# Late expert loads issued behind attention two, the layer norm's mean through a TensorE product, attention one's transposes three banks deep

**Trace summary.** One profiled execution on the slowest core, in us unless ns is written; L12 is line 12 of the kernel. 1 busy time (PEld: TensorE's weight loads), 2 busy tenths in 40 slices (PEclk: granted clock), 3 DMA queues, 4 the chain that ended last, 5 costly groups with the idle time before them and its releaser, 6 DMA issues.

```text
span 184.2 us, 3866 instructions; the slowest of 8 cores (179.3 to 184.2 us)
## 1 busy us (share of the span) xinstructions
PE 176.3 (96%) x1566; PEld 138.4 (75%) x1566; DVE 120.6 (65%) x336; ACT 92.4 (50%) x144; POOL 40.0 (22%) x45
## 2 busy tenths in 40 slices
PE   7999999999999999999999999999989598999994
PEld 7788785587777898988979778778878473326993
DVE  0576887699999978838924385965693348698000
ACT  4473665198958677855734236435996300002220
POOL 0007988558920430000500020010000001100000
PEclk9999999999999999999999999999999969999999
DMA  6999999200000894999539997078443439000000
GB/s 156 229 300 331 310 338 233 89 2 5 0 0 0 183 252 101 280 226 308 189 87 242 292 266 229 7 164 173 110 121 117 117 84 340 1 0 4 0 4 12
DMA packets 16786, 27.17 MB, mean 148 GB/s; under 512 B 863, under 2 KB 12049, under 8 KB 16386
## 3 DMA queue, kind: packets, MB, share of 16 engines
q1 hardware_dynamic: 16266, 26.59, 51.3%
q10 hardware_dynamic: 504, 0.35, 0.9%
HBM read 26.88 MB, written 0.06 MB: 146 GB/s over the span
## 4 chain that ended last, share of the span: by engine, by line
PE 89%; DVE 5%; issue 2%; ACT 2%; POOL 0%
PE psum L710 15%; PE psum L811 10%; PE psum L760 9%; PE psum L1091 6%; PE psum L1065 6%; PE psum L824 5%; PE psum L993 5%; PE psum L1007 4%; PE psum L774 3%; PE psum L889 3%; PE psum L903 3%; PE psum L692 3%; PE psum L722 3%; PE psum L841 2%; PE psum L733 2%
## 5 line engine op out<-in xcount | busy, mean ns | idle before, releaser
L811 PE MATMUL psum<-probsT,v 125*128 125x224 f32 x96 | 22.7, 363 | 0.1
L463 POOL TENSOR_TENSOR k_r<-k_var,minus_half 125x4 f32<-125x4 f32 x12 | 14.1, 1174 | 19.7 <-DVE k_var L1192 19.6
L811 PEld LDWEIGHTS psum<-probsT,v 125*128 125x128 f32 x96 | 16.3, 190 | 1.7 <-issue 0.9
L760 PE MATMUL psum<-kT_hi_lo,qT_hi 128*112 128x500 f32 x48 | 17.0, 404 | 0.3 <-issue 0.2
L587 ACT COPY probsT<-psum 125x448 f32<-125x448 f32 x17 | 9.0, 531 | 15.6 <-PE psum L824 15.5
L710 PE MATMUL psum<-w_hi,ctx_hi 128*125 128x512 f32 x40 | 16.7, 417 | 0.0
L1236 DVE CUSTOM_DVE_ANT_0 probs<-psum,mask 112x500 f32<-112x500 f32 x24 | 15.8, 674 | 1.4 <-issue 1.4
L710 PE MATMUL psum<-w_lo,ctx_hi 128*125 128x512 f32 x40 | 15.8, 395 | 0.0
L710 PE MATMUL psum<-w_hi,ctx_lo 128*125 128x512 f32 x40 | 15.8, 394 | 0.0
L824 PEld LDWEIGHTS psum<-ident,probs 112*125 112x125 f32 x96 | 14.0, 189 | 0.5
L549 ACT ACTIVATE k_sq<-k_tok 125x512 f32<-125x512 f32 x12 | 7.6, 633 | 13.2 <-DVE k_tok L1173 13.2
(11 more groups left out here) (243 smaller groups left out, 391.0 us busy)
## 6 DMA issues: line engine op xcount, KB each, us to landing
e_w<-in_e_w SPq DMA_DIRECT2D x10, 512.0 KB, 5.8
e_w<-in_e_w SPq DMA_DIRECT2D x6, 768.0 KB, 12.6
wq<-in_L_Wq SPq DMA_DIRECT2D x1, 2048.0 KB, 14.5
wo<-in_L_Wo SPq DMA_DIRECT2D x4, 512.0 KB, 7.6
e_b<-in_e_b SPq DMA_DIRECT2D x2, 748.0 KB, 8.3
e_w<-in_e_w SPq DMA_DIRECT2D x2, 640.0 KB, 12.7
ctx_raw<-in_ctxT SPq DMA_DIRECT2D x5, 250.0 KB, 8.4
w_raw<-in_w_kv SPq DMA_DIRECT2D x4, 256.0 KB, 5.9
```

What stands on the lines that cost most here:

```text
L463: pool.tensor_tensor(r, kvar[:, c % SLOTS, :], mhalf[:CH, 0:NKV], ALU.pow).then_inc(kr_ready, 1)
L760: mm = pe.matmul(ps[m % 3][:TT, 0:SB], qq[:, 2 * u:2 * u + 2, :].rearrange("p h s -> p (h s)"), kT[:, u // 2, part, n * SB:(n + 1) * SB], ...
L811: mm = pe.matmul(ps[6 + gk % 2][:, 0:QG], V[:CH, c, gk * HD:(gk + 1) * HD], pT[:, r % 2, cc, :], start=c == 0, stop=c == NC - 1)
```

**Starting point.**

| what | value |
|---|---|
| time, median of 3 runs (lowest to highest) | 186.57 us (185.36 to 186.86) |
| the profiled execution's own time | 186.06 us |
| its span, on the slowest core (core 3) | 184.2 us |
| PE busy | 176.3 us, 96% of the span |
| DVE busy | 120.6 us, 65% |
| ACT busy | 92.4 us, 50% |
| share of the chain that ended last | PE 89%, DVE 5%, issue 2%, ACT 2% |

**Reference program.**

```python
# layer 0: cross attention, 16 heads of 128, 4 key heads, 56 queries, 1500 keys, H = 256
scores = einsum('bhsd,bhed->bhse', rmsnorm(q), rmsnorm(k)) * 128 ** -0.5 + mask
x = x + tanh(g) * (einsum('bhse,bhed->bhsd', softmax(scores), v) @ Wo)      # "attention one"
x = x + tanh(g) * h_bitlinear(silu(gate) * up, w_down)                      # ternary weights
# layer 1: cross attention, 16 heads of 16, the same 1500 keys                "attention two"
delta = rs * (ctx @ Wo.T + bo)
mu, var = mean(delta), mean((delta - mu) ** 2)
delta = (delta - mu) / sqrt(var + 1e-5) * ln_gamma + ln_beta
x = x + tanh(g) * delta
# layer 1: mixture of 32 routed experts (top 6) and 2 shared ones, 256 -> 176 -> 256
logits = layernorm(x) @ router_w + router_b
y = sum over experts of gate_e * (relu(layernorm(x) @ w1_e + b1_e) @ w2_e + b2_e)
```

**Change tried.**

- Loads: the six transfers of the last three expert blocks are all issued once the last value product of attention two is done.
- Layer norm: the token's mean is no longer subtracted on VectorE. The accumulated sum of each half is scaled by the reciprocal root on ScalarE, a TensorE product with a constant matrix (-1/256 where two partitions hold the same token) puts minus the mean into the PSUM bank, and a second product with the identity adds `e_x_centred` to it, where there was a transposition.
- Attention one: the transposed probabilities go through three banks and three buffers, so three pairs are under way; all six blocks of scores of heads 2 and 3 are computed in a row ahead of the transposes. The third bank held small sums, which move to bank 7, and one buffer moves to the place of attention two's outputs.

```diff
+TSETS = 3
+T_BANKS = (4, 5, 3)
@@ SyncE
-            for i in range(2 * (NB - EARLY)):
-                if i >= NB - EARLY:
-                    sp.wait_ge(pv1_done, NC)
-                elif i:
-                    sp.wait_ge(s1_done, 3 * i + 2)
-                load_w1(EARLY + i // 2, i % 2)
+            sp.wait_ge(pv1_done, NC)
+            for b in range(EARLY, NB):
+                for k in range(2):
+                    load_w1(b, k)
@@ ScalarE
-                    act.copy(pT[:, r % 2], probs_columns(r)).then_inc(pt_copied, 1)
+                    act.copy(pT[r % TSETS], probs_columns(r)).then_inc(pt_copied, 1)
...
+            act.wait_ge(sums_ready, 1)
+            act.wait_ge(rstd_ready, 4)
+            act.mul(dsum3[:, :], dsum[:, :], rstd3[:, 0:1]).then_inc(sums_scaled, 1)
@@ TensorE, attention one
                 for r in range(PAIRS):
-                    if r >= 2:
-                        product(r - 2)
-                    if r >= 2:
-
-                        wait_copied(r - 2)
+                    if r >= TSETS:
+                        product(r - TSETS)
+                        wait_copied(r - TSETS)
...
-                    if r == (1 if gk == NKV - 1 else 0):
-                        between()
-                product(PAIRS - 2)
-                if gk >= 2:
-                    pe.wait_ge(o_copied, gk - 1)
+                    if r == 0 and gk == 0:
+                        scores(4 * NSB - 1)
+                    if r == TSETS - 1 and gk == NKV - 1:
+                        heads_out(range(HPG))
+                for r in range(PAIRS - TSETS, PAIRS - 1):
+                    product(r)
                 product(PAIRS - 1).then_inc(o_done, 1)
...
-                for n in range(2 * NSB - 1):
+                for n in range(2 * NSB - (gk == 1)):
                     scores(gk * 2 * NSB + n)
@@ TensorE, layer norm
+            pe.wait_ge(pairs_set, 1)
+            pe.wait_ge(sums_scaled, 1)
+            pe.matmul(ps[4][:, 0:P], dsum3[:, :].broadcast_to([P, P]), pair_mean[:, :], start=True, stop=False)
             pe.wait_ge(xn_ready, 4)
-            pe.transpose(ps[4][:, 0:P], xs[:, :], ident[:, :]).then_inc(xt_done, 1)
+            pe.matmul(ps[4][:, 0:P], xs[:, :], ident[:, :], start=False, stop=True).then_inc(xt_done, 1)
@@ VectorE, beside attention two
+                    ch.link(dve.tensor_tensor(dc[:, 0:TP], ident[:, 0:TP], ident[:, TP:], ALU.add))
+                    dve.tensor_scalar(pair_mean.rearrange("p (k s) -> p k s", k=2), dc[:, 0:TP].unsqueeze(1).broadcast_to([P, 2, TP]),
+                                      -1.0 / H, None, ALU.mult).then_inc(pairs_set, 1)
@@ VectorE, layer norm
-            ch.link(dve.scalar_tensor_tensor(out=d[:, :], in0=d[:, :], scalar=mv2[:, 0:1], in1=gamma[:, :],
-                                             op0=ALU.subtract, op1=ALU.mult, accum_out=dsum[:, 0:1]))
-            for to, of in swap:
-                ins = dve.tensor_copy(dsum[to, 1:2], dsum[of, 0:1])
-            ch.link(ins)
-            ch.link(dve.tensor_scalar(dmean[:, :], dsum[:, 0:1], dsum[:, 1:2], 1.0 / H, ALU.add, ALU.mult))
-            ch.link(dve.tensor_scalar(dc[:, :], d[:, :], dmean[:, 0:1], None, ALU.subtract))
+            dve.scalar_tensor_tensor(out=d[:, :], in0=d[:, :], scalar=mv2[:, 0:1], in1=gamma[:, :],
+                                     op0=ALU.subtract, op1=ALU.mult, accum_out=dsum[:, 0:1]).then_inc(sums_ready, 1)
+            dve.wait_ge(sums_ready, 1)
             dve.wait_ge(rstd_ready, 4)
-            dve.scalar_tensor_tensor(out=xs[:, :], in0=dc[:, :], scalar=rstd3[:, 0:1], in1=xc[:, :],
+            dve.scalar_tensor_tensor(out=xs[:, :], in0=d[:, :], scalar=rstd3[:, 0:1], in1=xc[:, :],
                                      op0=ALU.mult, op1=ALU.add).then_inc(xn_ready, 1)
```

More of the change, by code:

```diff
@@ L208, in flamingo_program @@
         dc = at("e_delta_numbers", 2 * H, [P])
+        pair_mean = at("e_pair_mean", H + P, [P])
         fin = at("e_finite", 2 * H + P, [P], I32)
@@ L221, in flamingo_program @@
         at = area("area_pT", 2 * 2 * QG)
-        pT = at("probsT", 0, [2, 2, QG])[:CH]
+        pT = [at(f"probsT_{n}", 2 * n * QG, [2, QG])[:CH] for n in range(TSETS - 1)]
         p.append(at("p1_last", 0, [2, KC * QR])[:, :, :])
@@ L258, in flamingo_program @@
         att, e_scale, e_bias = (sb(f"m_{n}", [CH, NC]) for n in ("attend", "exp_scale", "exp_bias"))
-        o1 = sb("o1T", [P, H1 // HR, TP])
-        o1_sum, o1_rec = sb("o1_sums", [P, H1 // HR * S]), sb("o1_recip", [P, H1 // HR * S // 32])
+        at = area("area_o1", H1 // HR * (TP + S))
+        pT.append(at("probsT_last", 0, [2, QG])[:CH])
+        o1 = at("o1T", 0, [H1 // HR, TP])
+        o1_sum, o1_rec = at("o1_sums", H1 // HR * TP, [H1 // HR * S]), sb("o1_recip", [P, H1 // HR * S // 32])
         bv1 = small[:, SMALL["bv1"]]
@@ L267, in flamingo_program @@
         st2, mv2 = sb("split_stats", [P, 12]), sb("split_mv", [P, 2])
-        dsum, dmean = sb("split_sums", [P, 2]), sb("split_mean", [P, 1])
+        dsum, dsum3 = sb("split_sums", [P, 1]), sb("split_sums_scaled", [P, 1])
         var3, rstd3 = sb("delta_var", [P, 1]), sb("delta_rstd", [P, 1])
@@ L314, in flamingo_program @@
         (k1_done, k1_hi_ready, k1_lo_ready, v1_done, v1_copied, ones1_set, q1_done, q1_ready, bv1_ready, qbh_ready, qbl_ready,
-         m_ready, s1_done, exp1_done, p1_ready, pv1_done, oc_set, oc_ready,
+         m_ready, pairs_set, sums_ready, sums_scaled, s1_done, exp1_done, p1_ready, pv1_done, oc_set, oc_ready,
          wo1_done) = (
@@ L318, in flamingo_program @@
                 "k_done", "k_hi", "k_lo", "v_done", "v_copied", "ones_set", "q_done", "q_ready",
-                "bv_ready", "q_blocks_hi", "q_blocks_lo", "mask_ready", "scores_done", "exp_done", "p_ready", "values_done",
+                "bv_ready", "q_blocks_hi", "q_blocks_lo", "mask_ready", "pairs_set", "sums_ready", "sums_scaled", "scores_done", "exp_done", "p_ready", "values_done",
                 "o_set", "o_ready", "wo_done"))
@@ L339, in probs_columns @@
         def probs_columns(r):
-            return ps[4 + r % 2][:CH, 0:2 * QG].rearrange("p (c q) -> p c q", c=2)
+            return ps[T_BANKS[r % TSETS]][:CH, 0:2 * QG].rearrange("p (c q) -> p c q", c=2)
         @block.sync
@@ L467, in _ @@
             pool.wait_ge(k_scaled, NC)
-            pool.memset(o1[:, :, S:], 0.0).then_inc(oc_set, 1)
-            pool.wait_ge(oc_set, 1)
             for k in range(2):
@@ L484, in _ @@
             pool.memset(v1[:CH, :, :, D1:], 1.0).then_inc(ones1_set, 1)
+            pool.memset(o1[:, :, S:], 0.0).then_inc(oc_set, 1)
             inverse_root(2)
@@ L794, in _, with values @@
                     queries()
-            def values(gk, between):
+            def values(gk):
                 pe.wait_ge(p_ready, 2 * gk + 2)
+                if gk >= 2:
+                    pe.wait_ge(o_copied, gk - 1)
                 def wait_copied(r):
@@ L810, in product @@
                         c = 2 * r + cc
-                        mm = pe.matmul(ps[6 + gk % 2][:, 0:QG], V[:CH, c, gk * HD:(gk + 1) * HD], pT[:, r % 2, cc, :],
+                        mm = pe.matmul(ps[6 + gk % 2][:, 0:QG], V[:CH, c, gk * HD:(gk + 1) * HD], pT[r % TSETS][:, cc, :],
                                        start=c == 0, stop=c == NC - 1)
@@ L823, in values @@
                             c = 2 * r + cc
-                            mm = pe.transpose(ps[4 + r % 2][:CH, cc * QG + j * TT:cc * QG + (j + 1) * TT],
+                            mm = pe.transpose(ps[T_BANKS[r % TSETS]][:CH, cc * QG + j * TT:cc * QG + (j + 1) * TT],
                                               probs[:TT, (2 * gk + j) % 4, c * CH:(c + 1) * CH], ident[:TT, :TT])
                     mm.then_inc(pt_done, 1)
-                    if r == (1 if gk == NKV - 1 else 0):
-                        between()
-                product(PAIRS - 2)
-                if gk >= 2:
-                    pe.wait_ge(o_copied, gk - 1)
+                    if r == 0 and gk == 0:
[4 more added lines that the diff above has]
+                    product(r)
                 product(PAIRS - 1).then_inc(o_done, 1)
@@ L868, in _ @@
                     pe.wait_ge(v_copied, NC)
-                    weight_sums(3, 0, 2)
+                    weight_sums(7, 0, 2)
                 if gk == 3:
-                    weight_sums(3, 2, 3)
-                values(gk - 1, lambda: scores((gk + 1) * 2 * NSB - 1))
+                    pe.wait_ge(o_copied, 2)
+                    weight_sums(7, 2, 3)
+                values(gk - 1)
             pe.wait_ge(s_masked, UNITS * NSB)
-            values(NKV - 1, lambda: heads_out(range(HPG)))
+            values(NKV - 1)
             def values1(i, first=0, last=2):
@@ L1251, in probs_out @@
                 dve.wait_ge(pt_done, gk * PAIRS + r + 1)
-                dve.tensor_copy(pT[:, r % 2], probs_columns(r)).then_inc(pt1_copied, 1)
+                dve.tensor_copy(pT[r % TSETS], probs_columns(r)).then_inc(pt1_copied, 1)
```

(4 more changed lines are left out.)

**Forecast.** TensorE was taken to bound the kernel, with 89% of the chain that ended last. Terms of 3.5 + 0.4 + 0.6 = 4.5 us off 186.57 gave 182.1, leaned to 181.9 us for less jitter; range 180.2 to 184.9 us.

**Outcome.** The kernel now needs 2.3% less time.

The changed kernel takes 181.81 us (median of 4 runs, 181.47 to 182.14) against 186.47 us before, beside it on the same chip: 0.9766 of the time, 95% interval 0.9735 to 0.9797. The forecast was 181.9 us with a range of 180.2 to 184.9 us. The profiled execution took 181.97 us at a span of 180.1 us.

The account below looks back on a forecast made before the run.

Parts of the forecast that it names:

- TensorE's instructions arrive late when bulk transfers run in attention two: Attention two, slowest core: two "issue" stretches, 0.58 and 2.14 us, that nothing in the program asks for; moving bulk transfers out removes them.
- The slowest core comes down to core 1, minus 3.5 us: Attention two: without bulk transfers the slowest core, 184.2 us, should look like core 1, 180.7 us: minus 3.5 us.
- the bias products' place in the order: End of attention two: bias products pushed behind the last value product, with 2.7 us of stretches, make most of 3.5 us.
- The loads start together near 145 us and land in time, nothing added: Expert loads: six start together near 145 us, the fourth block is wanted near 162 us; in time, nothing added.
- The layer norm gains 0.5 us and gives back 0.1: Layer norm: the last sum starts at GpSimd's root, minus 0.5 us; 0.1 us given back for scaling and the mean's product.
- ScalarE's scaling and the product of the means running beside the sum: Layer norm: both were to run beside the last sum, so only 0.1 us was given back for them.
- Three banks in attention one win 0.6 us: Attention one: three banks cover waits for late copies (four value products 0.90 us, undisturbed 0.77); 0.6 us over four heads.
- The other side: Norm and first expert products: late instructions cost 4.3 us, fourth block late by 2 us; 188.4 us; slower by over 1%: 0.04.
- the milder half of that rival: Expert products: the fourth expert block late by 2 us, part of the case ending at 188.4 us.

**Why the prediction was right in its total, and where its steps were off.**

The forecast was 181.9 us, the result 181.81 us. The main cause of the gain is that blocks of TensorE's instructions no longer arrive late while bulk loads run in attention two. With the loads alone moved, the old kernel takes 183.09 us instead of 186.34; with the loads alone put back, the new kernel takes 185.53 instead of 181.81. The loads thus carry 3.25 to 3.7 of the 4.66 us.

**TensorE's instructions arrive late when bulk transfers run in attention two: right, and shown; that they queue up behind the transfers is not.** TensorE's instruction queue moves packets of 16,384 bytes, and its stalls lie 256 instructions apart. Of the last 128 matmul records of attention two, the stall came after the 99th or 100th; 64 instructions (32 matmul records) added more than 120 us earlier moved it to the 67th, and with every load left in attention two the old kernel then took 183.33 us beside 186.20. The Trainium skill says, in "Runtime: NRT & Kernel Launch", section "Instruction fetch mechanics", that instructions are refilled in 16 KiB blocks of 256; the trace agrees, with 12 packets of 0.20 MB for TensorE's 3,132 loads and matmuls. The same section calls the crossing of such a block mostly hidden; here the measurement decides otherwise: without bulk traffic 0.2 to 0.45 us are open on five cores of the new kernel, and on three the profile names no such gap, and with it up to 2.98 us. The 256 instructions ahead of the last boundary run in about 2.6 us, since the last pieces' value products follow each other with no scores between (in the new kernel from 139.3 us, halfway through the products of an earlier piece, to 141.94 us). If a block is asked for when TensorE crosses into the one ahead of it, an undisturbed one took 3.0 us from there to its first product (139.3 to 142.28 us), and one that met a load 4.8 us (142.1 to 146.84 us on the slowest core before). The DMA records of the two cores, in the windows 139.5 to 141.1 us after and 144.3 to 145.6 us before, have the packet itself:

```profile
q8 instruction: 1, 0.02, 5.4%
```
```profile
q8 instruction: 1, 0.02, 4.4%
```

It starts at 139.6 and at 144.5 us. By its share of 16 engines it takes 1.4 and 0.9 us, and the first product follows 1.3 and about 1.5 us after its end. So beside a load it was no slower; it started later, 2.4 us after TensorE crossed into the block ahead and not 0.3 us. With the old schedule of the loads in the new kernel one core's packet came once a 512 KB transfer had moved, another's in the middle of one. What orders them was not tested.

**The slowest core comes down to core 1, minus 3.5 us: the size was right, the reading was not.** Core 1 was hit too: it had a stall of 1.14 us itself. Core 3 lost 0.58 and 2.14 us in stalls, and then more, because of its clock, not because of the bias products' place in the order, as the prediction had it. After the gap of 2.14 us its granted clock was 0.52 for the next 3.2 us, so near the lower of the two levels, 1.2 GHz, and 16 bias products took 1.98 us; on core 4, after a gap of 1.89 us, the clock stayed at 1.00 and they took 1.09 us. Together with the last value products (0.87 against 0.58 us) that is 1.2 us. So a full 3.9 us could be won on core 3. The bias products of core 3 and of core 4, and core 4's gap on its chain of waits:

```profile
148.26 1.98 PE L1017 MATMUL psum<-wo,bv_cols 128*64 128x128 f32 x16
```
```profile
147.53 1.09 PE L1017 MATMUL psum<-wo,bv_cols 128*64 128x128 f32 x16
```
```profile
144.77 1.89 issue
```

**The loads start together near 145 us and land in time, nothing added: wrong, and this paid part of it back.** The prediction took six transfers, three in attention two; they are eight, four and four. Issued together from 142.96 us on, the last one lands only at 162.98 us, and the expert products wait for weights: 1.4 us in all on the slowest core, 0.5 to 0.8 us on four others, none on three. Before, no core waited there. On the slowest core after, core 6, the first expert product stands 29.4 us ahead of the end, and 27.7 us before, so the late weights cost it 1.8 us. No stall at a block of instructions had met it before, when it ended at 179.4 us; it now ends at 180.1 us, although attention one is 1.2 us shorter. The cores that do not wait end at 179.1 us at most. So the last part of the new kernel waits for the loads, and by the difference of these spans about 1 us more could be had there, an estimate that no run tests.

**The layer norm gains 0.5 us and gives back 0.1: wrong, it gains 0.07 us.** The sum did start earlier, 3.40 us after the first operation on delta and not 3.83. But the step failed that had ScalarE's scaling and the product of the means running beside the sum. They start with it and end after it: scaling 0.29 us, then 0.46 us of product, and the product that replaces the transposition queues behind it. From the start of the sum to the copy of the result it is 1.13 us, not 0.77. The path is 4.53 us with the change and 4.60 us with the old norm put back.

**Three banks in attention one win 0.6 us: the mechanism was right, the term was too small.** From the first transpose to the first product of the next stage it took 41.44 us on the slowest core before (60.57 to 102.01) and 40.24 us on the slowest after (59.82 to 100.06): 1.2 us. From the chains of waits, before and after:

```profile
60.57 0.70 PE psum L824 x4
...
102.01 0.71 PE psum L889 x6
```
```profile
59.82 0.69 PE psum L828 x4
...
100.06 0.70 PE psum L895 x6
```

The prediction priced only four products that ran long (0.90 us for 0.77). The first head, in which products waited longest for their copies, took 8.76 us from its first transposes to its last product and takes 8.28 now, and the last eight product records of a head took 1.65 to 1.71 us where twelve now take 2.29. By the times, with the norm put back against the loads alone, it is 0.8 us (182.28 against 183.09).

**The other side, that the burst of loads would stall TensorE in the norm and the experts:** it did not happen. Behind attention two no stretch of "issue" over 0.14 us stands on the chain of any core of the new kernel; only the weights' delay, the milder half of that rival, came true with 1.4 us.

The sum by traces for core 3: 3.9 us for stalls and clock, 1.2 for attention one and 0.07 for the norm, less 0.8 us that it waits for weights and 0.4 us of stall that is left, makes 4.0 us. Its span fell by 4.9 us (184.2 to 179.3). Most of the rest it had won ahead of attention one, where nothing was changed (first transposes at 60.57 us before, 59.78 us after); the cores differ by 0.8 to 0.9 us there, before as after. The maximum over the cores fell by 4.1 us, the time by 4.66. Against the forecast terms, the weights' wait (0.8 us on core 3, forecast as nothing) and the norm (0.07 us for 0.4) were forecast too favourably, and attention one (1.2 us for 0.6) too low. That these errors nearly cancelled is luck: the total was better than its terms.

**What to carry to other kernels.**

Where TensorE stands still in the middle of a run of equal products and the profile names "issue", count records from the end of the stage on several cores: here the same count on all of them pointed to a block of instructions that came late, not to data. Bulk loads are best kept out of stretches in which short products run through their instructions fastest, and a few instructions more or less far ahead can move such a stall onto or off a load: 64 of them, 130 us ahead, changed the time by 2.9 us here. Loads that are moved have a new deadline: count them, and compare the landing of the last one with the first product that needs it. A warm-up of TensorE is not free to trim.

**What the runs showed of the hardware that was not expected.**

- 16 added products made a kernel faster: 183.33 against 186.20 us by the medians.
- A gap of 2.14 us cost TensorE its clock (0.52 over the next 3.2 us), a gap of 1.89 us on another core of the same run did not. The length of the gap alone does not decide it: in the new kernel with the old schedule of the loads, a gap of 1.43 us on one core was followed by a clock of 0.50 (143 to 145 us) and one of 1.69 us on another by 1.00 (145 to 149 us).
- With the warm-up cut from ten to eight large products and 18 tiny ones, the first products ran at about half speed on three of eight cores (2.85 for 1.59 us), while the profile's clock read 1.00 for them.
- The first product of a late block came 1.3 to 1.5 us after the end of its instruction packet in the DMA records of four cores, on three cores of the kernel before with a load beside it, and on one of the new kernel without.
